# A two-layer decoder on eight cores: three experts tile by tile, rotary sums reordered, the last gate taken before its norm, fillers taken out

## The chip, the cores and the metric

The kernel runs on the 8 cores of one Trainium2 chip. Each core does 4 of the 32 sequences, without talking to the others. The metric is the device time of the slowest core, in microseconds (us), as the median of several executions.

## What is computed

The input is x, 32 sequences of 64 tokens with 128 features, and a context of the same shape. Every step is followed by adding its input and normalizing over the features (layernorm). With the names that the text uses:

```
A  linear attention, 16 heads of 8, features elu(x)+1
B  causal cross attention to the context, softmax
C  mixture: 2 shared experts + 4 routed ones, top 2 by a softmax gate; relu, width 512
D  causal self attention; q and k turned by position:  Y*cos + turned(Y)*sin, biases on q and k
E  cross attention to the context with a relative bias and a key mask
F  probs = softmax(x @ Wr.T);  y = (gelu(x @ W1[7] + b1[7]) @ W2[7] + b2[7]) * probs[:, 7]
```

Only expert 7 of F is used. All six experts of C are computed for all tokens and weighted by the gate.

## The kernel before

A core has 256 tokens, in two tiles of 128 (t = 0 and 1). The norms are numbered 0 to 5 for A to F. The program of every engine is written out by hand: each of the five engines has one stream of instructions, and waits for semaphores which others count up. The order of a stream is fixed; an instruction that waits holds everything behind it on that engine.

**Loads.** SyncE issues all loads on one queue. It issues xT, then waits for GpSimd to have zeroed `row`, then issues `row` (L275), the rest of pack A (L276, all columns after the weights of k and v) and so on. The projection of A's queries (L328) waits for that pack.

**Attention bodies.** `attention_body` (TensorE L479, ScalarE L795, VectorE L1010) does B, D and E alike. Per tile VectorE takes the maximum of the scores (L987) and subtracts it (L1001), ScalarE exponentiates (L753), TensorE turns the probabilities by transposing (L432), ScalarE or VectorE copies them (L772, L1007), TensorE multiplies by the values (L459), VectorE divides (`divide_heads`, L929 and L931), TensorE turns the heads (L466), and projects them (L470) onto an open sum with the input (L477). The norm is `collect` (L936), `variance` (L940), `deviation`, which is a logarithm and an exponential on ScalarE (L726, L728) or a power on GpSimd (L1189), and `normalize` (L951). `turn_x` (L362) turns the result, and ScalarE copies it (`take_xT`, L732). `keep_busy` (L305) issues fillers: matmuls of zeros that nobody reads.

**C and F.** A hidden block j is 128 of the hidden width. `hidden` (L559) does one for both tiles, `hidden_half` (L550) for one; ScalarE applies relu or gelu (`activate`, L792), and `output` (L575) multiplies by the second weights into a sum per expert and tile. The first expert of C is done tile by tile, with four blocks each, and the other five with both tiles together and outputs three blocks behind. At the end the three last outputs of tile 0 stand ahead of those of tile 1. VectorE adds each expert's sum, weighted, into y_C (L1094). It normalizes tile 0 only after it has added and collected tile 1.

**From C to D.** TensorE opens the four sums of the turned q and k with their biases (`open_rotated`, L400), projects them (`project_rotated`, L383), VectorE multiplies by cosine and sine (L975) and adds (L982), ScalarE and GpSimd spread k over the heads (L745, L1231), and TensorE starts the scores (L418). `project_rotated(t, i)` is k for i = 0 and q for i = 1.

**F's gate.** Tile t's gate (L536) takes the normalized and turned x. VectorE takes the maximum and subtracts it (L1067, L1069), GpSimd raises e to it (L1206), VectorE divides (L1075 to L1079) and scales the output (L1129).

The lines that fix the order at the end of C, on ScalarE and on VectorE:

```
feed_forward(0)          # ScalarE: all activations
deviation(2, 0)
take_xT(2, 0)
take_xT(2, 1)
...
normalize(2, 0, y_C[:, 0, :])      # VectorE, behind the sums of both tiles
variance(2, 1)
normalize(2, 1, y_C[:, 1, :])
```

## Time and profile before

| what | value |
|---|---|
| median of 3 executions | 90.22 us (89.84 to 90.22) |
| the profiled execution's own time | 90.18 us |
| its span on the slowest core (core 2) | 88.0 us |
| spans of the eight cores | 87.2 to 88.0 us |
| mean granted TensorE clock of the cores | 0.990 to 1.000 |
| TensorE busy | 78.0 us (89% of the span) |
| TensorE's weight loads busy | 57.5 us (65%) |
| VectorE, ScalarE, GpSimd busy | 52.1, 47.8, 23.8 us |

The span runs from the first to the last instruction of a core; some 2 us of the time lie around it. All times of the trace count from the span's start. A matmul in fp32 is two instructions, and its recorded duration has a tail in which the next one already runs. In the rows below, PE is TensorE, PEld its weight loads, DVE VectorE, ACT ScalarE, POOL GpSimd and SPq the issue of a DMA by SyncE. L12 is line 12 of the kernel.

### The profile page before, as it was taken

Reading aid. Unit: us, or ns where it says so; the run is one execution under the profiler, and the core shown is the slowest. Engines: PE = TensorE matmul, PEld = TensorE weight load, DVE = VectorE, ACT = ScalarE, POOL = GpSimd, SP = SyncE. Lnnn points to the kernel's source line nnn. Section 1 sums busy time; section 2 is a strip of 40 time slices with the busy share of each in tenths; the row PEclk is TensorE's granted clock in tenths of the full one; section 3 lists DMA queues with packets and bytes.
Section 4 is the critical chain, followed back from the end, with each engine's and each line's share of the span. In section 5 each row is a group of like instructions: output and inputs, shape, how many; then the busy total and the mean of one; then the engine's idle time right before and its main releaser. Section 6 shows DMA issues by size and latency. Waiting matters only on the chain.

```text
span 88.0 us, 1860 instructions; the slowest of 8 cores (87.2 to 88.0 us)
## 1 busy us (share of the span) xinstructions
PE 79.5 (90%) x692; PEld 58.8 (67%) x692; DVE 52.9 (60%) x162; ACT 47.8 (54%) x122; POOL 23.7 (27%) x32
## 2 busy tenths in 40 slices
PE   6999996999989999999999998999989899999900
PEld 2595463347959899999999985347852278778700
DVE  0205899798734049952102758697765998742870
ACT  4115076479345655646464226969754488554850
POOL 7401156000002695000000025995000000227810
PEclk9999999999999999999999999999999999999999
DMA  1789899999995000000000000000000000000002
GB/s 13 129 220 257 229 281 272 300 346 331 255 134 205 2 0 0 4 0 0 7 0 0 0 0 0 0 0 7 0 0 0 0 0 7 0 0 0 0 0 60
DMA packets 3049, 6.73 MB, mean 77 GB/s; under 512 B 353, under 2 KB 1633, under 8 KB 3042
## 3 DMA queue, kind: packets, MB, share of 16 engines
q1 hardware_dynamic: 2754, 6.44, 27.4%
q10 hardware_dynamic: 288, 0.20, 0.7%
q8 instruction: 5, 0.08, 0.4%
q14 instruction: 2, 0.02, 0.0%
HBM read 6.50 MB, written 0.13 MB: 75 GB/s over the span
## 4 chain that ended last, share of the span: by engine, by line
PE 76%; DVE 11%; ACT 5%; issue 2%; POOL 2%; ACTq 0%; POOLq 0%
PE ps_s L559 10%; PE ps_m L459 7%; PE ps_s L575 6%; PE ps_s L418 5%; PE ps_s L305 4%; PE ps_t L432 4%; PE ps_m L575 4%; PE ps_s L550 3%; PE ps_t L575 3%; DVE row_max L987 3%; PE ps_m L470 3%; PE ps_m L305 2%; POOL g_exp L1206 2%; DVE heads L931 2%; DVE shifted L1001 2%
## 5 line engine op out<-in xcount | busy, mean ns | idle before, releaser
L792 ACT ACTIVATE shifted<-ps_s,pc 128x256 f32<-128x256 f32 (+1 forms) x36 | 14.5, 426 | 11.4 <-PE ps_s L559 7.6
L1189 POOL TENSOR_TENSOR rstd<-var_eps,minus_half 128x1 f32<-128x1 f32 x7 | 4.1, 584 | 48.5 <-DVE var_eps L944 48.5
L559 PE MATMUL ps_s<-xT,w_ff 128*128 128x256 f32 x40 | 11.9, 380 | 0.0
L987 DVE TENSOR_REDUCE row_max<-ps_s 128x16 f32<-128x1024 f32 x6 | 7.3, 1220 | 1.8 <-PE ps_s L418 1.7
L575 PE MATMUL ps_s<-w_ff,shifted 128*128 128x128 f32 x48 | 8.0, 280 | 0.0
L1001 DVE TENSOR_TENSOR shifted<-ps_s,row_max 128x512 f32<-128x512 f32 x12 | 7.7, 685 | 0.2
L575 PEld LDWEIGHTS ps_s<-w_ff,shifted 128*128 128x128 f32 x48 | 7.4, 191 | 0.6
L753 ACT ACTIVATE probs<-shifted 128x512 f32<-128x512 f32 x9 | 5.5, 631 | 2.4 <-DVE shifted L1001 2.3
L559 PEld LDWEIGHTS ps_s<-xT,w_ff 128*128 128x128 f32 x40 | 6.1, 192 | 0.0
L432 PE MATMUL ps_t<-pa,probs 128*128 128x128 f32 x36 | 5.7, 281 | 0.2
L432 PEld LDWEIGHTS ps_t<-pa,probs 128*128 128x128 f32 x36 | 4.0, 140 | 2.3 <-ACT probs L753 1.9
L550 PE MATMUL ps_s<-xT,w_ff 128*128 128x128 f32 x32 | 5.4, 291 | 0.1
L418 PE MATMUL ps_s<-k_heads_B,qT 64*64 64x512 f32 x32 | 4.8, 610 | 0.7 <-ACT qT L737 0.4
L1240 POOL TENSOR_TENSOR rel_keys<-rel,key_neg 128x1024 f32<-128x1024 f32 x2 | 4.7, 2358 | 1.7 <-DMA rel<-in_rel_table 1.7
L575 PEld LDWEIGHTS ps_m<-w_ff,shifted 128*128 128x128 f32 x32 | 4.8, 191 | 0.4
L575 PE MATMUL ps_m<-w_ff,shifted 128*128 128x128 f32 x32 | 4.9, 274 | 0.0
L305 PE MATMUL ps_s<-nothing 128*128 128x512 bf16 x10 | 4.0, 554 | 0.9 <-POOL nothing L1244 0.9
L550 PEld LDWEIGHTS ps_s<-xT,w_ff 128*128 128x128 f32 x32 | 4.2, 191 | 0.6 <-ACT shifted L792 0.4
L575 PE MATMUL ps_t<-w_ff,shifted 128*128 128x128 f32 x32 | 4.5, 280 | 0.1
L575 PEld LDWEIGHTS ps_t<-w_ff,shifted 128*128 128x128 f32 x32 | 4.1, 191 | 0.3 <-ACT shifted L792 0.3
L1094 DVE SCALAR_TENSOR_TENSOR y_C<-ps_m,g_weights,y_C 128x128 f32<-128x128 f32 x4 | 1.2, 347 | 4.5 <-PE ps_m L575 4.5
L772 ACT COPY probsT<-ps_t 128x512 f32<-128x512 f32 x6 | 3.5, 587 | 0.7 <-PE ps_t L432 0.4
(185 smaller groups left out, 165.3 us busy)
## 6 DMA issues: line engine op xcount, KB each, us to landing
w_ff<-in_w_experts SPq DMA_DIRECT2D x7, 512.0 KB, 12.9
pc<-in_pack_c SPq DMA_DIRECT2D x1, 605.0 KB, 10.8
rel<-in_rel_table SPq DMA_DIRECT2D x2, 256.0 KB, 17.1
b<-in_b_rows SPq DMA_DIRECT2D x1, 448.0 KB, 17.3
pb<-in_pack_b SPq DMA_DIRECT2D x1, 289.5 KB, 5.4
pa<-in_pack_a SPq DMA_DIRECT2D x1, 204.5 KB, 4.9
pb<-in_pack_b SPq DMA_DIRECT2D x1, 128.5 KB, 4.8
xT<-in_xT SPq DMA_DIRECT2D x1, 128.0 KB, 3.0
```

Source lines behind the costliest of these rows:

```text
L305: pe.matmul(bank_[:], nothing[:].broadcast_to([P, P]), nothing[:].broadcast_to([P, 512]), start=True, stop=True)
L418: mm = pe.matmul(ps_s[t][half][batch(b), :], q[rows_, batch(b)], k_heads[lay.name][rows_, t * BT + b, :, :], start=False, stop=True, skip_ ...
L432: mm = pe.transpose(ps_t[half][:, i * P:(i + 1) * P], probs[:, t, first:first + 2, :], ident)
L459: mm = pe.matmul(ps_m[t][batch(b), i * 2 * HV:(i + 1) * 2 * HV], probsT[:, t, i, batch(b)], v_heads[lay.name][:, t * BT + b, i, :], start= ...
L550: pe.matmul(h_bank[j % 3][:, tok(t)], w1(expert(f, 0), j), xT[:, 1 + 3 * f, tok(t)], start=True, stop=True).then_inc(s_mm1, 1)
L559: pe.matmul(h_bank[j % 3][:, 0:N], w1(e, j % FB), xT[:, 1 + 3 * f, :], start=True, stop=True)\
L575: pe.matmul(acc_bank[group][t][:, t * D:(t + 1) * D], h[:, (f * C_BLOCKS + j) % RING, tok(t)], w2(e, j % FB), start=first and t == 0 and g ...
L753: act.activation(probs[:, t, some, :], shifted[:, t, some, :], ACT.Exp, scale=HD**-0.5 if lay is not LAYER_E else 1.0).then_inc(s_exp, 1)
L792: act.activation(h[:, k % RING, some], h_bank[j % 3][:, some], ACT.Relu if f == 0 else ACT.Gelu, bias=W("C_b1" if f == 0 else "F_b1")[:, j ...
L987: dve.tensor_reduce(row_max[:, t, :], ps_s_tile[t][:].rearrange("p (h k) -> p h k", k=S), AX.X, ALU.max)\
L1001: dve.tensor_tensor(shifted[:, t, some, :], ps_s[t][half][:].rearrange("p (h k) -> p h k", k=S), row_max[:, t, some].unsqueeze(2).broadcas ...
L1240: pool.tensor_tensor(rel_keys[:, t, :, :], rel[:], key_neg[:, t, :].unsqueeze(1).broadcast_to([P, H, S]), ALU.add)\
```

## The change

- Loads: the columns of A's query weights and their bias get a DMA of their own, ahead of the wait for `row`; L328 waits for this one alone.
- B: VectorE normalizes tile 0 before it divides the heads of tile 1, and the other engines follow that order. The projection of tile 1's heads stands behind two hidden halves of C.
- C: the first two experts (8 blocks) and the last (4 blocks) are done tile by tile. ScalarE does tile 0's deviation between the activations of the last expert for tile 0 and for tile 1.
- To D: the sum (0, 0) is not opened with its bias; VectorE adds it, with two instructions in place of one. TensorE's order is new. VectorE takes products and sum (0, 0) before it normalizes tile 1; each other product is followed by its sum, but the last sum is taken in D's body, behind the first maximum.
- F's gate of tile 1: the gate's weights are centred once (two small matmuls and a copy, in D's body). In E, a turned copy of the raw sum is made by TensorE (two matmuls) and copied by ScalarE, and the gate is taken from it. VectorE takes the maximum before the norm, and multiplies by the deviation after it.
- Bodies: the fillers are gone ahead of and between the first transposes and ahead of the turned heads. Three fillers ahead of E's scores stay, as do those at the start.

```diff
-HALF_BLOCKS = 4
+APART = 2 * F // P
...
 C_BLOCKS, F_BLOCKS = (NS + NE) * FB, FB
+TOGETHER = C_BLOCKS - FB
+STEPS_C = C_BLOCKS + APART + FB
...
         def _(sp):
             sp.dma_start(xT_0[:], xT_in).then_inc(s_xT_in, 16)
+            sp.dma_start(pa[:, FIRST_A:SECOND_A], pack_a[:, FIRST_A:SECOND_A]).then_inc(s_pa_q, 16)
             sp.wait_ge(s_row_zero, 1)
             sp.dma_start(row[0:1, :], rows).then_inc(s_rows, 16)
-            sp.dma_start(pa[:, FIRST_A:], pack_a[:, FIRST_A:]).then_inc(s_pa, 16)
+            sp.dma_start(pa[:, SECOND_A:], pack_a[:, SECOND_A:]).then_inc(s_pa, 16)
             sp.dma_start(ctxT[:], ctxT_in).then_inc(s_ctx_in, 16)
...
+                pe.wait_ge(s_pa_q, 16)
                 pe.matmul(ps_m[0][:, 0:N], A("wq_lin"), xT_0[:], start=True, stop=True).then_inc(s_lin_q, 1)
...
+                biased = (t, i) == (0, 0)
+                if biased:
+
+                    pe.wait_ge(s_sum_C[T - 1], SHARED_SUM + 2)
                 for kind in range(2):
                     mm = pe.matmul(rotated[t][i][:, kind * P:(kind + 1) * P], W("D_w" + TURNED[i][kind]),
-                                   xT[:, LAYER_D.norm, tok(t)], start=False, stop=True, skip_group_check=True)
+                                   xT[:, LAYER_D.norm, tok(t)], start=biased and kind == 0, stop=True, skip_group_check=True)
                 mm.then_inc(s_rotated[i], 1)
 
             def project_values(t):
...
                 pe.wait_ge(s_rows, 16)
+                if i == 0:
+                    pe.wait_ge(s_sum_C[T - 1], SHARED_SUM + 1)
+                elif t == 0:
+                    pe.wait_ge(s_h, STEPS_C)
+                else:
+                    pe.wait_ge(s_sum_C[T - 1], SHARED_SUM + 3)
                 for kind in range(2):
                     pe.matmul(rotated[t][i][:, kind * P:(kind + 1) * P], R("D_b" + TURNED[i][kind]), ones,
...
 
                 n = lay.norm + 1
-                if lay is not LAYER_E:
-                    keep_busy(ps_m[0], 2 if lay is LAYER_B else 3)
                 turn_probs(lay, 0, 0)
-                keep_busy(ps_m[1], 1)
                 turn_probs(lay, 0, 1)
-                keep_busy(ps_m[1], 1)
                 attend(lay, 0, 0)
                 attend(lay, 0, 1)
                 turn_probs(lay, 1, 0)
...
                 if following:
                     pe.matmul(ps_s[1][1][:], nothing[:].broadcast_to([P, P]), nothing[:].broadcast_to([P, 512]),
                               start=True, stop=True).then_inc(s_marked, 1)
-                    keep_busy(ps_t[0], 1)
+                    centre_gate()
+                elif lay is LAYER_B:
+                    turn_x(1, 0)
                 else:
-                    keep_busy(ps_t[0], 2 if lay is LAYER_B else 1)
-                if lay is LAYER_E:
                     open_last(0)
                 turn_heads(lay, 1)
                 open_out(lay, 1)
+                if lay is LAYER_B:
+                    first_tile_C()
...
+                if lay is LAYER_E:
+                    open_turned_sum()
                 turn_x(n, 0)
                 project_out(lay, 1)
...
                     for half in range(HALVES):
                         scores(following, 1, half)
                 else:
-                    if lay is LAYER_E:
-                        gate(1, 0)
-                    first_tile(0 if lay is LAYER_B else 1)
-                    if lay is LAYER_E:
-                        gate(1, 1)
+                    turned_sum()
+                    gate(1, 0)
+                    first_tile_F()
...
+            def centre_gate():
+
+                pe.wait_ge(s_minus_mean, 1)
+                pe.matmul(ps_t[0][:, 0:NR], ident, W("F_gate"), start=True, stop=False)
+                pe.matmul(ps_t[0][:, 0:NR], minus_mean[:], W("F_gate"), start=False, stop=True)\
+                    .then_inc(s_centred_mm, 1)
+
+            def open_turned_sum():
+
+                pe.matmul(ps_s[1][1][:, 0:P], ident, xT[:, LAYER_E.norm, tok(1)], start=True, stop=False)
+
+            def turned_sum():
+
+                pe.matmul(ps_s[1][1][:, 0:P], W("E_wo"), headsT[:, 1, :], start=False, stop=True)\
+                    .then_inc(s_turned_sum_mm, 1)
+
+            def gate_raw():
+
+                pe.wait_ge(s_turned_sum, 1)
+                pe.matmul(logits_F[1], turned_y[:], gate_centred[:], start=True, stop=True).then_inc(s_gate_mm, 1)
...
 
+                if j % FB == 0:
+                    pe.wait_ge(s_w_in[expert(f, j)], 16)
                 if j == 0:
-                    pe.wait_ge(s_w_in[expert(f, 0)], 16)
                     pe.wait_ge(s_xT, normed(1 + 3 * f, t))
-                if j == 3:
-                    pe.wait_ge(s_h, step(f, 0, t))
...
-                pe.matmul(h_bank[j % 3][:, tok(t)], w1(expert(f, 0), j), xT[:, 1 + 3 * f, tok(t)],
+                mine = step(f, j, t)
+                if mine > 3:
+                    pe.wait_ge(s_h, mine - 3)
...
-                    output(f, j, 1)
-                    if f == 0 and j < HALF_BLOCKS - 1:
-                        hidden(0, HALF_BLOCKS + j)
-                if f == 1:
-                    return
-                for j in range(2 * HALF_BLOCKS - 1, C_BLOCKS):
-                    hidden(0, j)
+            def first_tile_C():
+
+                for j in range(APART):
+                    if j >= LAG:
+                        output(0, j - LAG, 0)
+                    hidden_half(0, j, 0)
+                    if j == 1:
+                        project_out(LAYER_B, 1)
+                    if j == 5:
+                        gate(0, 0)
+                turn_x(1, 1)
+                for j in range(APART - LAG, APART):
+                    output(0, j, 0)
+
+            def feed_forward_C():
+
+                for j in range(APART):
+                    if j >= LAG:
+                        output(0, j - LAG, 1)
+                    hidden_half(0, j, 1)
+                    if j == 2:
+                        gate(0, 1)
+                for j in range(APART, TOGETHER):
+                    hidden(j)
+                    for t in range(T):
+                        if t or j - LAG >= APART:
+                            output(0, j - LAG, t)
+                for j in range(TOGETHER, TOGETHER + LAG):
+                    hidden_half(0, j, 0)
                     for t in range(T):
                         output(0, j - LAG, t)
-                for t in range(T):
-                    for j in range(C_BLOCKS - LAG, C_BLOCKS):
-                        output(0, j, t)
+                hidden_half(0, C_BLOCKS - 1, 0)
+                for j in range(TOGETHER, C_BLOCKS):
+                    output(0, j, 0)
+                for j in range(TOGETHER, C_BLOCKS):
+                    hidden_half(0, j, 1)
+                    if j == C_BLOCKS - 2:
+                        output(0, TOGETHER, 1)
+                for j in range(TOGETHER + 1, C_BLOCKS):
+                    output(0, j, 1)
+
+            def first_tile_F():
+
+                for j in range(3):
+                    hidden_half(1, j, 0)
+                    if j == 1:
+                        gate_raw()
+                output(1, 0, 0)
+                hidden_half(1, 3, 0)
...
             for half in range(HALVES):
                 scores(LAYER_B, 1, half)
             attention_body(LAYER_B)
-            feed_forward(0)
-
-            pe.wait_ge(s_h, C_BLOCKS)
-            pe.wait_ge(s_sum_C[T - 1], SHARED_SUM + 3)
-            open_rotated(0, 0)
+            feed_forward_C()
+
+            turn_x(2, 0)
             open_rotated(0, 1)
+            project_rotated(0, 0)
+            project_rotated(0, 1)
             open_rotated(1, 0)
-            turn_x(2, 0)
+            turn_x(2, 1)
             open_rotated(1, 1)
-            project_rotated(0, 0)
-            turn_x(2, 1)
-            project_rotated(0, 1)
             project_rotated(1, 0)
             project_rotated(1, 1)
...
 
+            def take_centred():
+                act.wait_ge(s_centred_mm, 1)
+                act.copy(gate_centred[:], ps_t[0][:, 0:NR]).then_inc(s_centred, 1)
+
+            def take_turned_sum():
+                act.wait_ge(s_turned_sum_mm, 1)
+                act.copy(turned_y[:], ps_s[1][1][:, 0:P]).then_inc(s_turned_sum, 1)
+
...
                     act.preload_act_table_set("gelu_and_others")
                 else:
                     deviation(lay.norm + 1, 0)
-                take_headsT(lay, 1)
-                take_xT(lay.norm + 1, 0)
+                if lay is LAYER_B:
+                    take_xT(1, 0)
+                    take_headsT(lay, 1)
+                else:
+                    if following:
+                        take_centred()
+                    take_headsT(lay, 1)
+                    take_xT(lay.norm + 1, 0)
                 if following:
                     seed(1, 1)
                     take_q(following, 0)
+                    deviation(lay.norm + 1, 1)
                 else:
+                    if lay is LAYER_E:
+                        take_turned_sum()
                     act.wait_ge(s_pc, 16)
-                    for j in range(3):
...
                         activate(lay is LAYER_E, j, t=0)
-                if following:
-                    deviation(lay.norm + 1, 1)
-                if not following:
-                    activate(lay is LAYER_E, 3, t=0)
                 take_xT(lay.norm + 1, 1)
                 if following:
...
-            def feed_forward(f):
-                for j in range(HALF_BLOCKS):
-                    activate(f, j, t=1)
-                for j in range(HALF_BLOCKS, C_BLOCKS if f == 0 else F_BLOCKS):
-                    activate(f, j)
-                    if j == HALF_BLOCKS:
+            def feed_forward_C():
+                for j in range(APART):
+                    activate(0, j, t=1)
+                    if j == 3:
                         take_gate()
+                for j in range(APART, TOGETHER):
+                    activate(0, j)
+                for t in range(T):
+                    for j in range(TOGETHER, C_BLOCKS):
+                        activate(0, j, t=t)
+                    if t == 0:
+                        deviation(2, 0)
+
+            def feed_forward_F():
+                for j in range(F_BLOCKS):
...
             def rope_products(t, i):
 
                 dve.wait_ge(s_rotated[i], t + 1)
+                if (t, i) == (0, 0):
+                    for kind, table in enumerate(("cos", "sin")):
+                        last = dve.scalar_tensor_tensor(
+                            rotating[:, t, i, kind, :].rearrange("p (b s) -> p b s", b=BT),
+                            rotated[t][i][:, kind * P:(kind + 1) * P].rearrange("p (b s) -> p b s", b=BT),
+                            W("D_bk_columns")[:, kind:kind + 1], W(table).unsqueeze(1).broadcast_to([P, BT, S]),
+                            ALU.add, ALU.mult)
+                    last.then_inc(s_rope_mul, 1)
+                    return
...
             def attention_body(lay):
                 for t in range(T):
                     maximum(lay, t)
+                    if lay is LAYER_D and t == 0:
+                        rope_sum(1, 1)
                     for half in range(HALVES):
                         shift(lay, t, half)
...
                 dve.wait_ge(s_y, lay.tile(0))
                 collect(n, 0, y_sum[0])
                 variance(n, 0)
-                divide_heads(1, lay)
-                normalize(n, 0, y_sum[0])
+                if lay is LAYER_B:
+                    normalize(n, 0, y_sum[0])
+                    divide_heads(1, lay)
+                else:
+                    divide_heads(1, lay)
+                    normalize(n, 0, y_sum[0])
                 if lay is LAYER_D:
                     seed(1, 0)
                 dve.wait_ge(s_y, lay.tile(1))
                 collect(n, 1, y_sum[1])
                 variance(n, 1)
                 if lay is LAYER_E:
+                    router_maximum(0)
                     router_shift(0)
+                    router_maximum(1)
                 normalize(n, 1, y_sum[1])
+                if lay is LAYER_E:
+                    router_shift(1)
 
...
                                 variance(2, 0)
                 normalize(2, 0, y_C[:, 0, :])
                 variance(2, 1)
+                rope_products(0, 0)
+                rope_sum(0, 0)
                 normalize(2, 1, y_C[:, 1, :])
 
             def feed_forward_F():
-                router_shift(1)
...
                 gate_step(n)
             feed_forward_C()
-            rope_products(0, 0)
-            rope_sum(0, 0)
             rope_products(0, 1)
+            rope_sum(0, 1)
             rope_products(1, 0)
+            rope_sum(1, 0)
             rope_products(1, 1)
-            rope_sum(0, 1)
-            rope_sum(1, 1)
-            rope_sum(1, 0)
...
             make_constants()
+            pool.memset(minus_mean[:], -1.0 / D).then_inc(s_minus_mean, 1)
```

## Rows read from the trace of the kernel before

**Rows 1.** The page: GB/s moved by the DMA engines in 40 slices of 2.2 us

```profile
GB/s 19 137 184 265 262 295 281 309 324 344 249 257 48 0 0 0 4 0 0 7 0 0 0 0 0 0 0 7 0 0 0 0 0 7 0 0 0 0 0 60
```

**Rows 2.** Windows of core 2: us, each engine's busy (instructions), PEclk, DMA share, GB/s

```profile
31.00:52.00 21.00, 21.00 (x149) 19.61 (x149) 9.48 (x37) 10.35 (x24) 2.80 (x2) 1.00 0.01 1
...
86.00:86.50 0.50, 0.00 (x0) 0.00 (x0) 0.04 (x1) 0.00 (x0) 0.00 (x0) 0.68 0.47 131
```

**Rows 3.** Timeline (start us, us, engine line op xcount [idle before]), start

```profile
4.18 0.74 PE L314 MATMUL ps_t<-row 128*128 128x128 f32 x4
...
7.11 0.70 PE L328 MATMUL ps_m<-xT,pa 128*128 128x256 f32 x2 [0.85 <-DMA pa<-in_pack_a]
...
7.74 0.52 PE L337 MATMUL ps_s<-v_ones,phi_k 64*128 64x144 f32 x4
```

**Rows 4.** Timeline, end of layer B and the first blocks of C

```profile
24.37 0.20 ACT L728 ACTIVATE rstd<-log_var 128x1 f32<-128x1 f32 x1
...
24.99 0.40 DVE L951 TENSOR_SCALAR x_new<-ps_m,mean_var,rstd 128x128 f32<-128x128 f32 x1
...
26.24 0.90 PE L550 MATMUL ps_s<-xT,w_ff 128*128 128x128 f32 x6
...
26.79 0.88 ACT L792 ACTIVATE shifted<-ps_s,pc 128x128 f32<-128x128 f32 x3 [0.70 <-PE ps_s L550]
...
28.49 0.49 PE L575 MATMUL ps_s<-w_ff,shifted 128*128 128x128 f32 x2
...
29.03 1.41 PE L550 MATMUL ps_s<-xT,w_ff 128*128 128x128 f32 x8
```

**Rows 5.** Timeline, the last blocks of C

```profile
47.39 1.95 PE L575 MATMUL ps_t<-w_ff,shifted 128*128 128x128 f32 x16
...
48.71 0.35 DVE L1094 SCALAR_TENSOR_TENSOR y_C<-ps_t,g_weights,y_C 128x128 f32<-128x128 f32 x1 [0.94 <-PE ps_t L575]
...
49.70 0.29 ACT L726 ACTIVATE log_var<-mean_var,eps 128x1 f32<-128x1 f32 x1 [1.63 <-DVE mean_var L940]
...
50.03 0.20 ACT L728 ACTIVATE rstd<-log_var 128x1 f32<-128x1 f32 x1
```

**Rows 6.** Timeline, from C to layer D's scores

```profile
49.52 0.33 DVE L1094 SCALAR_TENSOR_TENSOR y_C<-ps_t,g_weights,y_C 128x128 f32<-128x128 f32 x1
...
51.56 0.35 DVE L951 TENSOR_SCALAR x_new<-y_C,mean_var,rstd 128x128 f32<-128x128 f32 x1 [0.67 <-POOL rstd L1189]
...
52.10 0.42 DVE L975 TENSOR_TENSOR rotating<-ps_m,pc 128x256 f32<-128x256 f32 x1 [0.19 <-PE ps_m L383]
...
52.33 0.27 ACT L732 COPY xT<-ps_t 128x128 f32<-128x128 f32 x1 [1.03 <-PE ps_t L362]
...
52.88 1.28 ACT L745 ACTIVATE k_heads_D<-qkT,pa 128x128 f32<-128x128 f32 x4 [0.29 <-DVE qkT L982]
...
54.18 0.68 DVE L982 TENSOR_TENSOR qkT<-rotating 128x128 f32<-128x128 f32 x3
...
54.52 1.19 PE L418 MATMUL ps_s<-k_heads_D,qkT 64*64 64x512 f32 x8 [0.28 <-DVE qkT L982]
```

**Rows 7.** Chain in order of time (one row), then timeline, fillers in layer B's body

```profile
19.46 0.22 PE ps_m L305
...
19.50 1.24 ACT L772 COPY probsT<-ps_t 128x512 f32<-128x512 f32 x2
...
20.26 1.08 PEld L459 LDWEIGHTS ps_m<-v_heads_B,probsT 128*64 128x64 f32 x32 [0.32 <-ACT probsT L772]
```

**Rows 8.** Timeline, the last feed-forward block and the gate

```profile
79.31 1.65 POOL L1206 TENSOR_TENSOR g_exp<-base_e,g_shifted 128x8 f32<-128x8 f32 x1
...
81.82 1.65 POOL L1206 TENSOR_TENSOR g_exp<-base_e,g_shifted 128x8 f32<-128x8 f32 x1 [0.85 <-DVE g_sum L1075]
...
82.38 1.11 PE L575 MATMUL ps_t<-w_ff,shifted 128*128 128x128 f32 x8
...
84.14 0.35 DVE L1129 SCALAR_TENSOR_TENSOR y_F<-ps_t,g_probs,x_new 128x128 f32<-128x128 f32 x1
```

98 lines of the change are left out of this document (54 added, 44 removed).

## The prediction

> **What bounds it now.** I read the windows by stage first, then the chain of waits, then the timeline of the places that the diff touches. In C, from 31 to 52 us, TensorE is busy all the time [rows 2]: there, work that leaves TensorE's stream is time won, and any wait put into it is time lost. Sixteen half-width passes take 1.95 us less a tail of 0.17, so 0.111 each; an output or a half hidden block (two passes) is 0.22 [rows 5]. The start waits for a load, the tail of the kernel for the gate, and the attention bodies for a ring of three engines. The sum is made against the profiled execution, 90.18 us, which lies 0.04 under the median, so it serves for both. A difference under 0.5% (0.45 us) can't be told from none.
>
> **Start, -0.65.** L328 starts at 7.11, when the pack lands, and TensorE has by then been idle for 0.85 [rows 3]. With a small load of its own it can run at about 6.2. At most the 0.85 is won; I take 0.75, since the next matmul, L337 (7.74 now [rows 3]), also wants the features of k. The new load stands ahead of `row`, for which L314 waits until 4.18 [rows 3], and the same stream follows from there. What this costs no row shows: at least nothing (the wait for GpSimd holds `row` anyway), at most 0.48, its 66 KB at the 137 GB/s of the slice from 2.2 us [rows 1]. I take 0.1, nearest to nothing, since `row` is a single short line. What moves up behind it has its data: later loads are issued at the same times.
>
> **End of B, -0.65.** The deviation is ready at 24.57, but x_new starts at 24.99, behind the heads [rows 4]. First in line, it starts at 24.62, 0.37 earlier, and the heads of tile 1 come some 0.46 later. The first hidden half, 26.24 now [rows 4], then starts 0.29 earlier, for it still stands behind the turn of those heads. The projection of tile 1 now lies behind it: +0.22. Eight half blocks with outputs (3.5 us) then cover tile 1's norm. So two waits of TensorE go: the one ahead of 29.03 (the two passes from 28.49 are over at 28.71: 0.32), and the one inside that row, 1.41 us for 8 passes that need 0.89 and the tail 0.17, of which I count 0.25 and leave 0.1 for a weight load that stays [rows 4]. ScalarE keeps up, with a half activation each 0.26 [rows 4]. -0.29 + 0.22 - 0.32 - 0.25 = -0.64.
>
> **More half blocks, +0.14.** Eight blocks become halves: 4 passes of 0.111 for 2 of some 0.213 (a full block with two outputs repeats each 0.88), so 0.0175 each.
>
> **The last expert, +1.46.** This is where I expect the change to lose. ScalarE's order is: four activations of tile 0, deviation, four activations of tile 1. The deviation waits for tile 0's mean, and so for tile 0's last output. That output starts at 48.28 now (47.39 and four outputs), VectorE's sum at 48.71, the logarithm at 49.70, the exponential at 50.03 until 50.23 [rows 5]: 1.95 after the output. Call the output's new start X. TensorE issues three hidden halves until X + 0.89 and then wants output (20, 1), whose activation stands behind the deviation: start X + 1.9, 0.37 long, so X + 2.32. The fourth hidden half follows, its activation ends 0.79 after it, and the last output starts at X + 3.38. Without the wait it would be X + 1.78. That is +1.60. In turn VectorE is done with tile 0 when tile 1's sum comes (now that sum could start at 49.38, 0.43 after the output at 48.95, and starts at 49.52 [rows 6]): -0.14. Nothing else comes of being early with tile 0, since VectorE normalizes it behind tile 1's sum, as before.
>
> **C to D, +0.91.** Let A be the start of VectorE's last sum, 49.52 now; A moves by -0.65 - 0.65 + 0.14 + 1.46 = +0.3. The way to the first projection is as long as before, and what `open_rotated` covered now lies open. The products (0, 0) start at A + 2.58 (52.10 now) [rows 6]. Two instructions of 0.35 replace one of 0.42 [rows 6]: the sum is at A + 3.30, and tile 1's normalize behind it at A + 3.50, where it was at A + 2.04 [rows 6]. Queued behind that: TensorE's turn at A + 3.90; ScalarE's copy, 0.77 behind the normalize's start and 0.27 long [rows 6], until A + 4.54, and behind this copy the spreading of k, 1.28 long [rows 6], until A + 5.8, where it started at A + 3.36; TensorE's last projections from A + 4.59, 0.89, and two masks of 0.21. The scores start at A + 5.91, bound by both; now they start at A + 5.00 [rows 6]. The products and sums of q are ready by then, and their new order gains nothing.
>
> **D's body, +0.2.** The sum (1, 1) stands between the first maximum and the first subtraction. Sums follow each other at 0.2 [rows 6]. The second tile's scores wait for it, and its maximum comes 0.3 later, still within ScalarE's slack.
>
> **Centring, +0.08.** Two tiny matmuls are four passes, 0.45 for a filler's 0.21, while TensorE waits for the heads, and one copy ahead of the heads' copy. Bounds: 0 and 0.3. Zeroing one more tile on GpSimd falls in an idle stretch: nothing.
>
> **Fillers, 0.** The chain puts two fillers per body on the path, as at 19.46 [rows 7]. But ScalarE copies the probabilities from 19.50, one per 0.62, and the values' weights wait for that copy, not for the filler [rows 7]. If the filler does bind, 0.1 per body is won.
>
> **End, -0.65.** GpSimd's power for tile 1 starts at 81.82, when the gate of the normalized x is there; tile 0's is over at 80.96 [rows 8]. By the raw sum, the shifted logits come at about 80.0, and the power follows tile 0's, itself 0.1 later: 81.1. The output of tile 1 starts at 84.14, while TensorE is done at 83.49 [rows 8] and gains 0.3 too, since its gate leaves the path; so nothing new binds before 0.7. One more matmul for tile 1's sum ahead of `turn_x` costs 0.05 of it.
>
> Sum: -0.65 - 0.65 + 0.14 + 1.46 + 0.91 + 0.2 + 0.08 - 0.65 = +0.84, or **91.0 us**.
>
> **Rivals.**
>
> *The clock falls.* TensorE's last matmul ends at 83.49 (82.38 + 1.11 [rows 8]), and the granted clock, full until then, reads 0.68 in the half microsecond from 86.0 [rows 2]: it fell from 2.4 to 1.2 GHz after TensorE had done nothing since. The change leaves TensorE some 1.1 us of work in the 4 us after X, and takes the zeros out of the bodies. Against it: no single hole is over 1.5 us. If it falls to 1.2 GHz at X + 4, the projections, masks and scores up to D's body (3 us of passes) take longer; half of them, +1.5, gives 92.5 us. The Trainium skill, "TensorE: Matmul & The Clock Gate", Part 4, says that a transpose does not count as busy for the clock in the way of a matmul. No row decides this, as the fillers stand among the transposes; by that rule the bodies would be the place where it falls, and the sum would be the same +1.5 or more. Chance 0.22.
>
> *Faster: the fillers were on the path.* The chain names L305 for some 0.22 at six such places in the three bodies [rows 7], 1.3 us in all. If each is a real delay, the sum is 89.7. It decides where at least 1.2 of these 1.3 us are real, for less leaves the time near no change. Against it stand the waits for ScalarE's copy [rows 7]. Chance 0.14.
>
> *The two losses are half as large.* If the activation of tile 1 or the late normalize finds another cover (for instance tile 0's statistics sooner, or D's masks and spreading overlapping more), 1.2 of the 2.4 us go and the time is 89.9 to 90.5, near no change. Against it: both follow from the order of one stream. Chance 0.14.
>
> **Numbers.** The forecast has 0.50, with a range of its own of 90.4 to 91.7 (load 0 to 0.48, centring 0 to 0.3, and 0.3 for hops). Faster: 0.14 and some of the halved losses, 0.18. Same: 0.17. Slower: 0.65. The range from 89.6 to 92.6 takes in the rivals' own values.
>
> **What would show it.** Right: TensorE idle for some 1.4 us in the last expert of C, released by ScalarE, with the logarithm between two groups of activations; x_new of tile 1 behind the first rotary sum; scores of D about 6 us after VectorE's last sum of C; the second power directly behind the first at the end; L328 at about 6.2. Wrong: no hole in the last expert, first layers' lead lost to a late `row`, a granted clock under 1 before 84 us, or bodies of D and E shorter by 0.4 each.

## The result, and the profile after

The changed kernel takes 97.87 us (median, 97.59 to 98.02), the kernel before 90.16 us beside it: a ratio of 1.086 with an interval of 1.082 to 1.090. It is slower, as forecast, but by 7.7 us and not by 0.8, so the time lies far outside the range of the prediction. The profiled execution took 97.59 us; its spans are 93.0 to 95.6 us, and the slowest core, 5, is the one that the lines show. The medians below are over all executions, but a ratio leaves out those in which one die ran slower or which took over 1.5% more than the fastest of their kernel; of experiment 2 that leaves one execution of four, and so no ratio.

The two traces were cut at the same seven instructions. All but two of the stretches agree over the eight cores of a kernel to about 0.02 us, unless something disturbs a core, so each can be compared alone. The exceptions are the first (14.02 to 14.90 over the cores before, 14.00 to 15.26 after) and, in the kernel after, the one to E's scores (10.84 to 12.39). "A" is VectorE's last sum of C; the last row ends where the last DMA of the result is issued.

| stretch (us) | before, core 2 | after, core 5 | change | predicted |
|---|---|---|---|---|
| span's start to B's scores | 14.90 | 15.07 | +0.17 | -0.65 |
| B's scores to C's first hidden half | 11.34 | 11.00 | -0.34 | -0.29 |
| to A | 23.28 | 24.76 | +1.48 | +1.25 |
| A to D's scores | 5.00 | 5.87 | +0.87 | +0.91 |
| D's scores to D's first subtraction | 2.48 | 5.94 | +3.46 | +0.2 |
| to E's scores | 9.65 | 12.39 | +2.74 | +0.08 |
| E's scores to the issue of the last result's DMA | 19.42 | 18.61 | -0.81 | -0.65 |

So four of the seven are near what was forecast. Two, in D's body, hold 6.2 of the 7.6 us by which the span grew, and the first doesn't bring its gain: its median over the cores is 14.65 before and 14.60 after.

**The last expert and the way to D.** Timeline of core 5 of the kernel after, C's end (start us, us, engine, line, operation, tiles, count, idle before and its releaser):

```profile
48.30 0.29 ACT L793 ACTIVATE log_var<-mean_var,eps 128x1 f32<-128x1 f32 x1 [1.57 <-DVE mean_var L1029]
48.62 0.20 ACT L795 ACTIVATE rstd<-log_var 128x1 f32<-128x1 f32 x1
48.73 0.87 ACT L868 ACTIVATE shifted<-ps_s,pc 128x128 f32<-128x128 f32 x3
49.14 0.49 PE L618 MATMUL ps_t<-w_ff,shifted 128*128 128x128 f32 x2 [1.20 <-ACT shifted L868]
...
50.83 0.35 DVE L1213 SCALAR_TENSOR_TENSOR y_C<-ps_t,g_weights,y_C 128x128 f32<-128x128 f32 x1 [2.63 <-PE ps_t L618]
...
53.25 0.61 DVE L1066 SCALAR_TENSOR_TENSOR rotating<-ps_m,pc 128x128 f32<-128x128 f32 x2 [1.21 <-PE ps_m L400]
53.89 0.29 DVE L1080 TENSOR_TENSOR qkT<-rotating 128x128 f32<-128x128 f32 x1
54.10 0.34 DVE L1040 TENSOR_SCALAR x_new<-y_C,mean_var,rstd 128x128 f32<-128x128 f32 x1
54.26 1.08 POOL L1348 TENSOR_TENSOR k_heads_D<-qkT,pa 128x512 f32<-128x512 f32 x1 [1.59 <-DVE qkT L1080]
54.36 0.42 DVE L1073 TENSOR_TENSOR rotating<-ps_s,pc 128x256 f32<-128x256 f32 x1
54.81 0.69 DVE L1080 TENSOR_TENSOR qkT<-rotating 128x128 f32<-128x128 f32 x1
```

The logarithm stands between the two groups of activations, and TensorE waits 1.20 us for the first activation behind it (some 1.4 was forecast); in [rows 5] the same logarithm came behind everything. Further down, tile 1's x_new stands behind the first rotary sum, 3.27 behind A (2.04 in [rows 6], 3.50 forecast), and the scores (PE L441) start at 56.70, 5.87 behind A (5.91 forecast). The last line is to be kept in mind: a sum that takes 0.29 elsewhere takes 0.69, beside an instruction of GpSimd (54.26) that reads SBUF too.

**D's body.** The same timeline, a little later:

```profile
57.88 1.22 DVE L1085 TENSOR_REDUCE row_max<-ps_s 128x16 f32<-128x1024 f32 x1 [0.87 <-PE ps_s L441]
...
58.94 3.63 POOL L1339 TENSOR_TENSOR k_heads_B<-kT_E,pa 128x2048 f32<-128x2048 f32 x1
59.02 3.69 DVE L1080 TENSOR_TENSOR qkT<-rotating 128x128 f32<-128x128 f32 x1
62.64 1.28 DVE L1099 TENSOR_TENSOR shifted<-ps_s,row_max 128x512 f32<-128x512 f32 x2
62.77 0.40 PEld L441 LDWEIGHTS ps_s<-k_heads_D,qkT 64*64 64x64 f32 x8 [4.32 <-DVE qkT L1080]
62.77 2.08 PE L441 MATMUL ps_s<-k_heads_D,qkT 64*64 64x512 f32 x8 [3.83 <-DVE qkT L1080]
```

Here the time goes. The moved sum (1, 1), 0.29 us elsewhere, takes 3.69. It starts 0.08 behind GpSimd's spreading of E's keys (3.63 us) and ends 0.14 behind its end; so it is on all eight cores. Everything that VectorE and TensorE have next stands behind it: the first subtraction, and tile 1's scores, ahead of which TensorE does nothing for 3.83 us. In the kernel before the two subtractions stood beside the same spread (timeline of core 2):

```profile
57.00 1.29 DVE L1001 TENSOR_TENSOR shifted<-ps_s,row_max 128x512 f32<-128x512 f32 x2
57.13 3.63 POOL L1222 TENSOR_TENSOR k_heads_B<-kT_E,pa 128x2048 f32<-128x2048 f32 x1
```

The eight score passes behind the hole then take 2.08 us, and those of [rows 6] took 1.19. The windows of that core show the clock beside it (busy of PE, PEld, DVE, ACT, POOL with the instructions, then the granted clock, DMA share and GB/s):

```profile
62.00:66.00 4.00, 3.23 (x14) 1.62 (x15) 3.03 (x4) 1.24 (x3) 0.57 (x1) 0.50 0.01 4
66.00:70.00 4.00, 4.00 (x43) 3.59 (x42) 2.29 (x6) 2.85 (x7) 0.00 (x0) 0.50 0.00 0
70.00:74.00 4.00, 3.86 (x50) 3.39 (x48) 2.69 (x8) 2.23 (x8) 0.00 (x0) 0.85 0.00 0
```

The granted clock fell at 61.0, some 2 us into the hole, and stands at 0.50, the 1.2 GHz level, until about 71 us, although TensorE is busy again. All eight cores show the fall, the shortest (core 2) for some 3 us.

**Start, end of B, end.** Lines of the same core from three places:

```profile
3.84 1.17 PE L327 MATMUL ps_t<-row 128*128 128x128 f32 x4
...
6.89 0.60 PE L341 MATMUL ps_m<-xT,pa 128*128 128x256 f32 x2
...
24.73 0.41 DVE L1040 TENSOR_SCALAR x_new<-ps_m,mean_var,rstd 128x128 f32<-128x128 f32 x1 [0.66 <-ACT rstd L795]
...
26.07 0.61 PE L593 MATMUL ps_s<-xT,w_ff 128*128 128x128 f32 x4
...
87.64 3.26 POOL L1323 TENSOR_TENSOR g_exp<-base_e,g_shifted 128x8 f32<-128x8 f32 x2
...
91.71 0.35 DVE L1249 SCALAR_TENSOR_TENSOR y_F<-ps_t,g_probs,x_new 128x128 f32<-128x128 f32 x1 [0.15 <-PE ps_t L618]
```

The query projection (L341) no longer waits for its load, yet starts at 6.89, hardly ahead of the 7.11 of [rows 3], since the passes before it take longer (1.17 against 0.74 for the first four). The two powers on GpSimd now stand directly one behind the other (two in 3.26 us; in [rows 8] 0.86 lay between them).

### The profile page after: what moved, and what is told of

Read it like the earlier page. It is cut to its first block, busy times and chain, and to the rows that moved or that the text cites. A ratio compares the mean times of both kernels' runs of the same rounds, so it can differ in the third digit from the quotient of the medians.

```text
span 95.6 us, 1896 instructions; the slowest of 8 cores (93.0 to 95.6 us)
## 1 busy us (share of the span) xinstructions
PE 80.3 (84%) x697; PEld 61.4 (64%) x697; DVE 55.6 (58%) x163; ACT 50.2 (53%) x132; POOL 24.0 (25%) x33
## 4 chain that ended last, share of the span: by engine, by line
PE 68%; DVE 20%; ACT 5%; issue 3%; POOL 1%; ACTq 0%; DVEq 0%; POOLq 0%
PE ps_s L593 7%; PE ps_s L441 7%; PE ps_s L618 6%; PE ps_m L482 5%; PE ps_s L602 5%; PE ps_t L618 5%; PE ps_t L455 4%; PE ps_s L318 4%; DVE qkT L1080 4%; DVE row_max L1085 4%; PE ps_m L618 4%; PE ps_m L493 2%; DVE x_new L1040 2%; DVE shifted L1099 1%; PE ps_m L500 1%
## 5 line engine op out<-in xcount | busy, mean ns | idle before, releaser
L868 ACT ACTIVATE shifted<-ps_s,pc 128x128 f32<-128x128 f32 (+1 forms) x44 | 16.6, 396 | 8.8 <-PE ps_s L593 4.1
L593 PE MATMUL ps_s<-xT,w_ff 128*128 128x128 f32 x64 | 11.4, 280 | 0.0
L593 PEld LDWEIGHTS ps_s<-xT,w_ff 128*128 128x128 f32 x64 | 9.1, 192 | 0.3 <-ACT shifted L868 0.2
L618 PE MATMUL ps_s<-w_ff,shifted 128*128 128x128 f32 x48 | 8.7, 282 | 0.0
L455 PEld LDWEIGHTS ps_t<-pa,probs 128*128 128x128 f32 x36 | 4.8, 167 | 4.7 <-ACT probs L828 4.6
L455 PE MATMUL ps_t<-pa,probs 128*128 128x128 f32 x36 | 6.9, 333 | 0.8 <-ACT probs L828 0.6
L602 PE MATMUL ps_s<-xT,w_ff 128*128 128x256 f32 x24 | 7.2, 380 | 0.0
L441 PE MATMUL ps_s<-k_heads_D,qkT 64*64 64x512 f32 x16 | 3.2, 848 | 3.8 <-DVE qkT L1080 3.8
L618 PE MATMUL ps_t<-w_ff,shifted 128*128 128x128 f32 x32 | 5.3, 288 | 1.2 <-ACT shifted L868 1.2
L441 PE MATMUL ps_s<-k_heads_B,qT 64*64 64x512 f32 x32 | 4.8, 610 | 0.8 <-DVE k_heads_B L1047 0.5
L1080 DVE TENSOR_TENSOR qkT<-rotating 128x128 f32<-128x128 f32 x4 | 5.0, 1240 | 0.1
```

Source lines behind the costliest of these rows:

```text
L441: mm = pe.matmul(ps_s[t][half][batch(b), :], q[rows_, batch(b)], k_heads[lay.name][rows_, t * BT + b, :, :], start=False, stop=True, skip_ ...
L455: mm = pe.transpose(ps_t[half][:, i * P:(i + 1) * P], probs[:, t, first:first + 2, :], ident)
L593: pe.matmul(h_bank[(mine - 1) % 3][:, tok(t)], w1(expert(f, j), j % FB), xT[:, 1 + 3 * f, tok(t)], start=True, stop=True).then_inc(s_mm1, 1)
L602: pe.matmul(h_bank[(step(0, j) - 1) % 3][:, 0:N], w1(e, j % FB), xT[:, 1, :], start=True, stop=True)\
L618: pe.matmul(acc_bank[group][t][:, t * D:(t + 1) * D], h[:, (f * C_BLOCKS + j) % RING, tok(t)], w2(e, j % FB), start=first and f == 0 and ( ...
L868: act.activation(h[:, k % RING, some], bank_[:, some], ACT.Relu if f == 0 else ACT.Gelu, bias=W("C_b1" if f == 0 else "F_b1")[:, j:j + 1]) ...
```

## The experiments

Twelve kernels ran. Theory (1): GpSimd's spread and the late sum exclude each other, and the hole that this leaves lets the clock fall. Rivals: the sum is slow in that place whoever runs beside it; or the clock and the missing fillers explain it all.

**1. The sum back in its place.** The kernel after, VectorE:

```diff
+            rope_sum(1, 1)
             attention_body(LAYER_D)
...
-                    if lay is LAYER_D and t == 0:
-                        rope_sum(1, 1)
```

> The changed kernel with the rotary sum (1, 1) back ahead of layer D's first maximum. Theory P (the sum, two SBUF inputs, can't run beside GpSimd's 3.6 us spread of E's keys): the sum takes 0.3 again, 3.4 us go, and since TensorE's hole of 3.8 us goes too, the granted clock stays full in D's body, another 2.5 us or so: about 91.7 us, where the blind sum had put the whole change (91.0). Rival (the clock falls because the fillers are gone and C's end has holes, whatever the sum does): about 94.3 us with a clock of 0.5 for a good part of D's body.

Measured: 92.69 us (92.38 to 94.11), a ratio of 1.024 to the kernel before (1.021 to 1.028). The stretch to the first subtraction is 2.44, the one to E's scores 9.54, and the others, the start aside, are as after on six of the eight cores. The stretches of an undisturbed core, the start aside, add up to 1.0 us more than in the kernel before. By the two ratios one line moved is worth some 5.5 us of the 7.7. The slowest core, 4, loses another 1.8 us in C's first blocks (hidden half to A in 26.54), which experiments 8 to 10 take up. On one of the eight cores the clock still fell, at the end of C; windows of core 1 of this kernel:

```profile
50.00:52.00 2.00, 0.97 (x7) 0.59 (x6) 0.99 (x5) 0.36 (x1) 0.00 (x0) 1.00 0.00 0
52.00:54.00 2.00, 2.00 (x11) 2.00 (x12) 0.15 (x2) 0.27 (x1) 0.55 (x1) 0.54 0.00 0
```

TensorE was busy for half of the stretch from 50 to 52, and then ran at 0.54; on this core A to D's scores took 6.72 in place of 5.87. Core 5 was as little busy (0.99) and kept the full clock, so no run shows what decides between two such cores. This is the rival of the prediction by which the clock falls at the end of C, as the price of one core in eight.

**2. The sum left late, GpSimd's spread behind it.** The kernel after, GpSimd:

```diff
+            pool.wait_ge(s_rope_q, 2)
             mask_keys("E", slice(0, HH))
```

> The changed kernel with the sum (1, 1) left behind the first maximum, but GpSimd starts the spread of E's keys only when this sum is done. Theory P: the sum takes 0.3, D's second scores come 0.3 to 0.5 later than with the sum early: 91.7 to 92.0 us. Rival (it is the place in VectorE's stream, not the neighbour on GpSimd): the sum or the wait before it stays long and the time stays near 97.9 us.

Measured: 93.89 us as median, 92.33 for the profiled execution. Timeline of core 5 of this kernel:

```profile
58.41 0.28 DVE L1080 TENSOR_TENSOR qkT<-rotating 128x128 f32<-128x128 f32 x1
...
58.78 3.63 POOL L1339 TENSOR_TENSOR k_heads_B<-kT_E,pa 128x2048 f32<-128x2048 f32 x1 [0.41 <-DVE qkT L1080]
```

In the same place the sum takes 0.28, and the two stretches of D's body 2.52 and 9.57, with the clock full from 57 to 70 us on all eight cores. So it is not the place, and not the missing fillers: it is the neighbour.

**3. The kernel before with the late sum alone.** VectorE:

```diff
-            rope_sum(1, 1)
             rope_sum(1, 0)
...
                     maximum(lay, t)
+                    if lay is LAYER_D and t == 0:
+                        rope_sum(1, 1)
```

> The kernel before with this one edit: the sum (1, 1) goes behind D's first maximum. Theory P: in the kernel before too, GpSimd's spread (57.13 to 60.76) is running when the maximum ends at 56.97, or nearly so; the sum ends at about 60.8: +3.6 us, and with the fall of the clock +2.5 more: about 96.2 us. If the body's fillers keep the clock up: 93.8 us. If the sum comes just ahead of the spread and is quick: 90.4 us, and the spread waits.

Measured: 91.08 us, ratio 1.008 (1.005 to 1.011). The large loss did not come. Timeline of core 2 of this kernel:

```profile
56.63 0.28 DVE L982 TENSOR_TENSOR qkT<-rotating 128x128 f32<-128x128 f32 x1
56.67 3.73 POOL L1223 TENSOR_TENSOR k_heads_B<-kT_E,pa 128x2048 f32<-128x2048 f32 x1
```

Here the sum came 0.04 ahead of the spread, and it is the spread that is longer, 3.73 in place of 3.63. After, the spread came 0.08 ahead. Counted from A, the sum starts at 7.36 here and at 8.19 in the kernel after, the spread at 7.40 and 8.11: both came later there, the sum by a little more, and the order turned. A lead of less than 0.1 us decides whether VectorE loses 3.4 us or nothing, with the same line of code in both. Even so D's body got longer: 0.09 to the first subtraction and 0.39 from there to E's scores.

**4. The hole filled.** In the kernel after the sum stays late, and 17 fillers stand ahead of tile 1's scores in TensorE's stream:

```diff
             masks(LAYER_D, 1)
+            keep_busy(ps_m[0], 17)
```

> The changed kernel, its late sum kept, with 17 fillers of 0.21 us in TensorE's hole ahead of D's second scores (matmuls of zeros that nobody reads). If the half clock follows from this hole: no fall, about 2.5 us less than the changed kernel, 95.3 us, with VectorE's sum still 3.7 long. If the clock falls for other reasons: about 97.9 us.

Measured: 96.45 us (95.28 to 97.35), ratio 1.064 (1.054 to 1.074). Timeline of core 5 of this kernel:

```profile
57.90 3.88 PE L318 MATMUL ps_m<-nothing 128*128 128x512 bf16 x17
...
58.14 3.69 DVE L1081 TENSOR_TENSOR qkT<-rotating 128x128 f32<-128x128 f32 x1
```

and its windows:

```profile
62.00:66.00 4.00, 3.68 (x50) 2.35 (x51) 3.77 (x6) 3.20 (x6) 0.00 (x0) 1.00 0.02 4
66.00:70.00 4.00, 3.98 (x54) 3.38 (x52) 3.06 (x10) 2.78 (x10) 0.00 (x0) 1.00 0.00 0
```

The sum still takes 3.69, but in this execution no core's clock falls in D's body, the eight score passes behind the hole take 1.19 and not 2.08, and the stretch to E's scores is 9.57 on all cores, where it was 10.84 to 12.39. That separates the two: the wait costs 3.5 us, the clock after it 1.3 to 2.8. The time gives back 1.4 us, less than the slowest cores' 2.8, since in this execution core 1's query projection started at 8.22, later than on any core of the kernel after.

**5. The load of the queries' weights alone.** The kernel before with only the pack's split (SyncE; the query projection waits for `s_pa_q`):

```diff
             sp.dma_start(xT_0[:], xT_in).then_inc(s_xT_in, 16)
+            sp.dma_start(pa[:, FIRST_A:SECOND_A], pack_a[:, FIRST_A:SECOND_A]).then_inc(s_pa_q, 16)
             sp.wait_ge(s_row_zero, 1)
```

> The kernel before with the split load alone (query weights and bias ahead of the wait for row). By the blind sum: -0.65 us, 89.6. Rival, from the two traces read over all eight cores (row's load lands up to 1.2 us later in kernels with the split, and the first matmuls of some cores run at half pace until 5 to 6 us): what is won behind L328 is given back ahead of L314 on the slowest core: 90.2 to 90.6, no gain.

Measured: ratio 1.001 (0.999 to 1.003): nothing. The query projection starts at 6.25 to 7.08 over the cores, before at 6.24 to 7.11.

**6. The deviation behind all of ScalarE's activations**, on top of experiment 1. ScalarE, in C:

```diff
                     for j in range(TOGETHER, C_BLOCKS):
                         activate(0, j, t=t)
-                    if t == 0:
-                        deviation(2, 0)
+                deviation(2, 0)
```

> The changed kernel with the sum (1, 1) early (as in the first experiment) and tile 0's deviation behind the activations of tile 1. By the blind step on the last expert: TensorE's hole of 1.4 us ahead of output (20, 1) goes, the last sum of C comes some 1.5 us earlier: 91.0 to 91.2 us, from 92.5. Rival (the deviation would then be late for the normalize of tile 0): the last sum is early but x_new is not, and about 1 us less is won.

Measured: 91.97 us over all eight executions, which range from 90.46 to 92.91; ratio 1.009 (1.005 to 1.012). C's hidden half to A takes 23.58 in place of 24.76. In the timeline of its core 1 (A is the last line) nothing in TensorE's stream of the last expert waits for more than 0.20:

```profile
47.74 0.88 ACT L868 ACTIVATE shifted<-ps_s,pc 128x128 f32<-128x128 f32 x3 [0.80 <-PE ps_s L593]
...
49.18 0.28 ACT L793 ACTIVATE log_var<-mean_var,eps 128x1 f32<-128x1 f32 x1
...
49.86 0.35 DVE L1210 SCALAR_TENSOR_TENSOR y_C<-ps_t,g_weights,y_C 128x128 f32<-128x128 f32 x1 [1.45 <-PE ps_t L618]
```

**7. Tile 1's normalize ahead of the first products**, on top of experiment 1. VectorE:

```diff
+                normalize(2, 1, y_C[:, 1, :])
                 rope_products(0, 0)
                 rope_sum(0, 0)
-                normalize(2, 1, y_C[:, 1, :])
```

> The changed kernel with the sum (1, 1) early and VectorE's normalize of tile 1 ahead of products and sum (0, 0). By the blind step from C to D: the scores of D start 5.1 to 5.3 us after the last sum of C instead of 5.87, so 91.8 to 92.0 us, from 92.5. Rival (TensorE's new order binds, since the turn of tile 1 stands behind three projections and an opening): less than 0.3 is won.

Measured: ratio 1.020 (1.016 to 1.023). A to D's scores takes 5.26 in place of 5.87; the way of before takes 5.00. Two thirds of this loss was the normalize's place; the ratio (experiment 1 has 1.024) is too coarse to show 0.6 us.

**8. No fillers in the bodies.** The kernel before without them, TensorE:

```diff
-                if lay is not LAYER_E:
-                    keep_busy(ps_m[0], 2 if lay is LAYER_B else 3)
                 turn_probs(lay, 0, 0)
-                keep_busy(ps_m[1], 1)
                 turn_probs(lay, 0, 1)
-                keep_busy(ps_m[1], 1)
...
-                    keep_busy(ps_t[0], 1)
-                else:
-                    keep_busy(ps_t[0], 2 if lay is LAYER_B else 1)
```

> The kernel before without the fillers that the change takes out of the bodies. By the blind sum 0 to -0.3 us: 89.9 to 90.2, with a full clock. Rival 1 (the fillers were on the path, as the chain has it): 88.9. Rival 2 (they hold the clock up): a granted clock under 1 somewhere between 18 and 80 us, and over 91 us.

Measured: 91.15 us, ratio 1.009 (1.007 to 1.012). The stretches of B, D and E are 0.05, 0.12 and 0.05 shorter on every core, yet the kernel is 0.8 slower. The loss is on three of the eight cores, in C's first blocks. Timeline of core 2 of this kernel:

```profile
27.84 0.28 PE L543 MATMUL ps_s<-xT,w_ff 128*128 128x128 f32 x1
29.01 0.38 PE L543 MATMUL ps_s<-xT,w_ff 128*128 128x128 f32 x1 [0.89 <-issue]
```

The second pass of one fp32 matmul comes 1.17 behind the first, and TensorE waits for nothing that the profile shows ("issue"); the granted clock is 1.00 there. From the first hidden half to A this core takes 24.41 and not 23.28.

**9 and 10. The fillers by body.** The kernel before again. Experiment 9 takes them out of D and E:

```diff
-                if lay is not LAYER_E:
-                    keep_busy(ps_m[0], 2 if lay is LAYER_B else 3)
+                if lay is LAYER_B:
+                    keep_busy(ps_m[0], 2)
```

and experiment 10 out of B (both with the other places in the same way):

```diff
-                if lay is not LAYER_E:
-                    keep_busy(ps_m[0], 2 if lay is LAYER_B else 3)
+                if lay is LAYER_D:
+                    keep_busy(ps_m[0], 3)
```

> The kernel before, without the fillers of D's and E's bodies; those of B stay. Theory: what the fillers held off is only in B, so here the three saved fillers ahead of each first turn count for themselves: 0.1 to 0.2 us less, 90.0 to 90.2 us, and no hole marked 'issue' over 0.5 us in any core's TensorE at 28 to 29.5 us. Rival (fillers keep the clock up in every body): granted clock under 0.9 in D's body, 58 to 64 us, and 91 us or more.

> The kernel before, without the fillers of B's body alone. Theory: the +0.8 us of taking all the fillers out is B's: 90.9 to 91.3 us, and a hole marked 'issue' of 0.6 to 1.5 us at 28 to 29.5 us in TensorE of one or two cores. Rival (the holes are chance, and the +0.8 comes from D and E): 90.0 to 90.4 us.

Measured: 90.21 us, ratio 0.997 (0.996 to 0.999) for 9, and 91.43 us, ratio 1.009 (1.006 to 1.012) for 10. So the whole loss is B's, and D's and E's fillers cost 0.2. But the profile of 10 shows no hole marked "issue" of over 0.5. Windows of its core 6 (the first is for one microsecond):

```profile
24.00:25.00 1.00, 0.32 (x5) 0.26 (x3) 0.86 (x3) 0.20 (x1) 0.00 (x0) 1.00 1.19 186
...
26.00:28.00 2.00, 2.00 (x12) 2.00 (x12) 1.04 (x4) 1.10 (x3) 0.57 (x1) 0.51 0.67 220
28.00:30.00 2.00, 2.00 (x11) 1.87 (x11) 0.00 (x0) 0.49 (x2) 0.81 (x1) 0.64 0.05 20
```

On this core the clock fell at 26.0, after TensorE had been busy for 0.32 of the microsecond from 24 (0.85 on core 0 before, at nearly the same place of its stream), and hidden half to A took 24.87. Cores 2, 4 and 5 of the same execution were busy for 0.31 or 0.32 of that microsecond and kept the full clock, so this alone does not decide it. B's fillers hold off two different things. Over all profiles, that stretch is late by 0.15 to 1.8 us on 11 of the 64 cores of the eight kernels without B's fillers, and on none of the 48 of the six with them: seven of the eleven have such a hole (0.34 to 1.52), one the lower clock, and three, late by 0.15 to 0.42, neither. The time is that of the slowest of eight cores, so one such core is enough.

**11 and 12. What paid, alone.** Experiment 11 keeps B's new order with B's fillers put back, experts one and two tile by tile, the gate from the raw sum, and no fillers in D and E. The load, expert six and the way to D are as before.

```diff
-TOGETHER = C_BLOCKS - FB
+TOGETHER = C_BLOCKS
...
+                if lay is LAYER_B:
+                    keep_busy(ps_m[0], 2)
...
-                    if lay is LAYER_D and t == 0:
-                        rope_sum(1, 1)
...
+            rope_products(0, 0)
+            rope_sum(0, 0)
             rope_products(0, 1)
```

Experiment 12 differs from it in one part: expert six tile by tile, with the deviation behind both tiles' activations.

> The parts of the change that paid, alone: B's new order of experts one and two with B's fillers back, the last gate of tile 1 from the raw sum, no fillers in D and E; the load in one piece, expert six in one, and the stage at the end of C and ahead of D with its sums as in the kernel before. Theory (the parts add up): -0.3 for the first dispatch of half 0, -0.8 at the end, -0.1 for the fillers of D and E: 88.9 to 89.5 us. Rival (what is won in front is waited for in C): 89.6 to 90.1 us.

> The same with expert six tile by tile, and the variance of C's tile 0 behind both tiles' activations. Theory: expert six tile by tile costs even so, as tile 1's transform starts behind all four of tile 0's activations: 0.2 to 0.5 us over the kernel with it in one, 89.2 to 89.9 us. Rival (only the place of the variance cost): as the other or below, 88.7 to 89.3 us.

Measured: 89.16 us, ratio 0.985 (0.982 to 0.988) for 11, 1.5% faster than the kernel before; 91.02 us, ratio 1.005 (1.002 to 1.007) for 12. The stretches of 11 against before: 11.06 (-0.28), 23.05 (-0.23), 4.99, 2.49, 9.54 (-0.12), 18.62 (-0.80): together -1.4, which is what was measured. In 12, hidden half to A is 23.57 (+0.52 against 11) and A to D's scores 4.84 (-0.15): expert six tile by tile loses 0.37 net with the deviation out of its way. That explains 0.4 of the 1.8 us between the two. Another part lies outside the cores' spans: the time is 2.4 to 3.6 us longer than the longest span in the twelve executions of 12, and 2.1 to 2.2 in the six of 11; no run shows why. In the profiled execution of 12 that part is 0.2, and the rest is core 0, whose start is late (timeline of that core):

```profile
4.67 1.23 PE L326 MATMUL ps_t<-row 128*128 128x128 f32 x4 [0.62 <-DMA row<-in_rows]
5.68 1.06 PE L328 MATMUL ps_s<-row 128*128 128x128 f32 x4
...
8.24 1.06 PE L340 MATMUL ps_m<-xT,pa 128*128 128x256 f32 x2
```

One core late by itself is seen in 6 of the 12 executions of 12 and in 2 of the 6 of 11, so it isn't shown that 12 meets it more often; up to C's last expert the two have the same code.

## Why the prediction was right or wrong

**The sign was right, the size was not.** The largest part of the loss has a cause that the prediction did not have.

- *D's body, +0.2: this step failed.* It priced the moved sum by other sums, "0.2" apart, and asked only who waits for it. It did not ask who runs beside it. Both instructions stood in the trace of before: GpSimd's 3.63 us spread of E's keys starting right behind the first maximum (which ends at 56.97), and a sum with both inputs in SBUF. They never met, since the sums were done before. The step cost +3.46 of waiting and, through the hole that it tore, 1.3 to 2.8 us at the lower clock (experiments 1, 2 and 4). The Trainium skill, "SBUF — State Buffer", section "Who interferes with whom", states it: a VectorE instruction with two inputs in SBUF contends with a GpSimd instruction that reads SBUF, whoever issues first holds the shared ports for the whole instruction, and the other blocks. The traces agree on who waits: the sum takes 3.69 us for 0.29 when it is 0.08 behind, the spread 3.73 for 3.63 when it is 0.04 behind, which is only 0.10 of the 0.24 us in which both are under way. The two subtractions that stand there otherwise have one input in PSUM, and took 1.29 us together beside the spread in the kernel before, as in the kernel after when it was over (1.28).
- *The clock falls: the rival's mechanism was right, its place was not.* It was put into the end of C, where it came on one core in the profile of one experiment. It came in full in D's body, behind a hole of 3.8 us, when the rival's own argument against itself was that no hole is over 1.5. Its 1.1 us of work for TensorE in the 4 us after X were too few as well: TensorE was busy for 2.7 of the 4 us from 46.9, where X falls on core 5. Its side remark, that taking zeros out from among the transposes would let the clock fall in the bodies by the rule of the Trainium skill, "TensorE: Matmul & The Clock Gate", Part 4, did not come true in experiment 9, whose D and E bodies kept the full clock on all cores; behind B's body (experiment 10) it fell on one core of eight, while three others with as little work there kept it.
- *Start, -0.65: failed.* It took one core's trace for all, and took the load for the only thing that bounds. On the other cores L328 started at 6.24 to 6.90, with the pack in one piece. What sets the start is also the pace of the passes before it (below). Experiment 5: 0.
- *Fillers, 0: failed.* The step looked only at what a filler delays, and named no price for what it holds off. Taking them out changes next to nothing on most cores, but those of B cost +0.8 us on the slowest (experiments 8 and 10); D's and E's give back 0.2 (experiment 9). The rival by which the fillers were on the path is out: its 1.3 us were 0.2.
- *The last expert, +1.46:* right in its mechanism, a little small: +1.70 came, as 1.18 for the deviation's place (experiment 6) and 0.52 for expert six tile by tile (experiment 12 against 11). The forecast had 1.60 and -0.14 for these. It compared with an order that waits for nothing, and with the deviation out of the way there still is a loss; that tile 1's first hidden half stands behind all of tile 0's fits it and was not tested. With the way to D 0.15 shorter, 0.37 of the loss stays.
- *C to D, +0.91:* right, +0.87, of which 0.61 is the normalize's place (experiment 7).
- *Centring, +0.08:* nothing. The stretch through D's body takes 9.54 with it and without fillers (experiment 1) and 9.54 with neither (experiment 9).
- *End of B, -0.65:* -0.29 was forecast for the first dispatch, -0.34 measured (-0.28 with the fillers). The rest, +0.22 - 0.32 - 0.25, and +0.14 for more half blocks, make -0.21 together: experiment 11 has -0.23 in that stretch.
- *End, -0.65:* -0.80. Right, a little small.

The parts that were forecast as gains and did come (1.3 us), and 0.1 for the fillers of D and E, make the 1.4 us of experiment 11. The range missed because the lock was neither a term nor a bound of the sum, and the clock stood in it with a hole of 1.5 us, not of 3.8.

Still open: what holds TensorE up in the "issue" holes of C's first blocks, and what decides on which core the clock falls. The holes end at 27.8 to 29.4 us, while the last loads end, and only without B's fillers. That the instructions themselves arrive late beside these loads is a guess, which no run tests.

## What to carry to other kernels

When an instruction is moved, list what runs on the other engines at its new place, GpSimd above all, and not only who waits for it: here a sum of 0.3 us behind a spread of 3.6 us, both reading SBUF, cost 3.5. A place that works by a lead of 0.04 us is no place; order the two by a wait (experiment 2) or move the short one well ahead. And judge fillers by the slowest of all cores over several profiles: those that change nothing on most cores can be what keeps one core in eight from a hole or a slow clock.

## What the runs showed of the hardware that was not expected

- The wait on the shared ports is there in small in the kernel after too: the rotary sum at 54.81, beside GpSimd's 1.08 us spread of D's keys, takes 0.69 in place of 0.29 (in experiment 1 another takes 0.91), and ends 0.16 behind the spread's end, much as behind the long one (0.14).
- TensorE starts at about half pace on every core: the seven fillers from 0.88 take 3.0 to 3.2 us, and seventeen take 3.88 in experiment 4. When this ends differs: before 3.8 us on core 5 of experiment 8, at some 6 us on core 5 of the kernel after, past 9 on core 0 of experiment 12 (above), where a group of four passes takes 1.06 in place of 0.61. The granted clock reads 1.00 throughout; no run shows whether that reading holds there. For that reason and for the landing of loads, A's query projection starts anywhere between 5.5 and 8.2 us over all traces, and a core carries its delay to the end of the kernel.
- Seventeen matmuls of zeros held the clock through a hole of 3.8 us (experiment 4: 1.00 behind it, 0.50 without, on the same core).
